# A 64-step pipeline with expert batches in its gaps: gathers, scatters, exponentials and turning transfers in another order

## Chip, cores and metric

The kernel runs on one core of a Trainium2 chip. The metric is device time in microseconds (us). Before the change it is 3637.26 us, the median of three runs (3636.36 to 3643.18). Differences under about 0.2% cannot be told from none.

## What is computed

Sixteen sequences of 256 tokens with 128 channels pass a prologue (modulated layer normalisation, a wavelet-like attention) and then four transformer layers, which take nearly all the time. Cut to what matters, one layer is:

```
h = _rms(x, ln1_w[l])
q, k, v = h @ wq, h @ wk, h @ wv              # 16 query heads, 4 key/value heads of 64
q = q * c + _rot_half(q) * sn                  # k likewise
attn = softmax(q k^T / 8 + causal_bias);  x = clip(x + (attn v) @ wo, -100, 100)
h = _rms(x, ln2_w[l])
logits = h @ wr;  two best of 8 experts per token, weights comb
x = clip(x + sum_e comb_e * (silu(h @ wg[e]) * (h @ wu[e])) @ wd[e], -100, 100)
```

All inputs and outputs are float32.

## The kernel before

The prologue ends near 230 us. Then one loop passes 66 times, `it` from -1 to 64. Pass `it` is one sequence of one layer (layer `it // 16`, sequence `it % 16`), and three sequences are in work in it: the *coming* one (`it + 1`) is normalised and projected, the *present* one (`it`) does its attention in four groups of four heads, called q = 0 to 3, and the *old* one (`it - 1`) finishes groups 2 and 3, its output projection and its routing. All engines run this loop in an order written out by hand, each its own instructions, and meet at semaphores; no engine passes an instruction that waits.

The experts work on batches of eight sequences. Routing sorts token rows into a DRAM buffer (`rows_in`), 20 pairs of tiles are fetched with their experts' weights, multiplied and put back (`rows_out`), and sixteen passes later the next layer's pass gathers them. The 42 half steps of a batch lie in eight numbered places of the following passes (`half_step_places`), so of eight steps of the loop, counted from one `low_h` (L1560) to the next, five have expert work in all places, one in some and two in none. I call the first *full* steps. The last batch runs alone at the end.

What the change touches, by engine:

- POOL: `gather` (L1250) issues four indirect DMAs that fetch the coming sequence's expert rows, `scatter` (L1274) four that send the old one's rows; `normalise` (L1283) multiplies the exponentials by the inverse sums; `rope_adds` (L1300) adds the two halves of the rotation; `root` (L1256, L1258) makes the inverse root mean square.
- DVE: `combine` (L1537, L1541) adds the gathered rows to x, and everything of the new layer starts from it; `rope` (L1546) multiplies the projections by tables; `mask_and_max` (L1566, L1568, L1572), `invert` (L1577), `copy_o` (L1581); `low_rows` and `low_gated` (L1658, L1669) make low parts for the experts and free the PSUM banks that the tensor engine takes next.
- ACT: `exps` (L1049, eight instructions a group), `copy_probs` (L1056), `copy_v` (L1060), `square_rows` and `square_routed` (L1070), `scale_rows` (L1082), `copy_routed` (L1098).
- SP: `turn_halves` (L626) moves each projection's halves to the other half's partitions, 20 DMAs of 64 KB a pass.
- PE: `attend` transposes a group's probabilities (L778) and weighs the values with them (L796, L798); `turn_h` (L811) starts the coming sequence. PSUM has three rings of banks, and the ring that `weigh` (in `attend`) uses is shared with the experts' transposes: its bank comes free when `low_rows` has run.

## Time and profile before

| | |
|---|---|
| median of three runs | 3637.26 us |
| profiled execution | 3633.08 us, span 3631.3 us |
| busy share of the span | PE 75%, DVE 62%, ACT 56%, POOL 51% |
| mean granted clock of TensorE | 0.894 |

No engine is busy all the time: the loop's length comes from chains that pass from engine to engine, so a row's start time and the wait in brackets behind it matter more than the sums. In a timeline row the numbers are start and length in us, and the bracket holds the idle time before the row and what ended it.

### The profile page before, as it was taken

What the parts mean: (1) busy time and instruction counts of PE and PEld (TensorE: products, weight loads), DVE (VectorE), ACT (ScalarE), POOL (GpSimd) and SP (SyncE); (2) the same over time, 40 slices, a digit from 0 to 9 for tenths busy, and PEclk for the clock granted to TensorE, in tenths of its full rate; (3) what the DMA queues carried; (4) which work ended last, traced back from release to release, by engine and by line L of the source; (5) the groups of instructions that cost most, each with busy time, mean ns of one, the idle gap of its engine ahead of it and who ended that gap; (6) DMA issues with size and microseconds to landing.
All of it is one profiled execution on the core that took longest, in us unless ns stands there. A gap on an engine that the chain in (4) does not pass through costs nothing.

```text
span 3631.3 us, 67188 instructions
## 1 busy us (share of the span) xinstructions
PE 2710.9 (75%) x20406; PEld 2150.5 (59%) x20406; DVE 2249.1 (62%) x8164; ACT 2016.7 (56%) x7080; POOL 1860.8 (51%) x1662
## 2 busy tenths in 40 slices
PE   5227677888778887888778877888788887888573
PEld 2225555666566665666556665666566665766462
DVE  5775556666566666766666666666666656666343
ACT  3126665665556666666656665665656665565321
POOL 0025555444565566545565556554655555555413
PEclk9559988999889998999999999999999989999665
DMA  9112222555246643554256633564256623553374
GB/s 375 69 50 66 66 68 64 165 175 153 70 130 195 198 127 96 172 169 142 64 165 195 197 97 97 184 187 119 72 173 202 205 72 96 172 176 109 116 250 138
DMA packets 327989, 511.67 MB, mean 141 GB/s; under 512 B 56352, under 2 KB 175680, under 8 KB 327104
## 3 DMA queue, kind: packets, MB, share of 16 engines
q1 hardware_dynamic: 311248, 473.79, 42.4%
q0 software_dynamic: 16384, 33.59, 2.9%
q8 instruction: 167, 2.74, 0.3%
q14 instruction: 190, 1.56, 0.1%
HBM read 316.58 MB, written 106.69 MB: 117 GB/s over the span
## 4 chain that ended last, share of the span: by engine, by line
PE 38%; ACT 16%; DVE 15%; POOL 13%; SPq 8%; issue 6%; DMA 5%; POOLq 0%; another core or an unknown queue 0%; DVEq 0%
ACT arena L1049 9%; PE psum L778 6%; PE psum L796 6%; SPq L626 5%; POOL rows_in L1274 5%; POOL arena L1283 4%; DVE arena L1546 3%; PE psum L846 3%; DMA arena<-arena 3%; PE psum L798 3%; DVE arena L1568 2%; PE psum L753 2%; PE psum L896 2%; POOL arena L1300 2%; PE psum L897 2%
## 5 line engine op out<-in xcount | busy, mean ns | idle before, releaser
L1049 ACT ACTIVATE arena<-arena 128x128 f32<-128x128 f32 (+1 forms) x2048 | 900.9, 445 | 47.8 <-DVE arena L1572 40.1
L1283 POOL TENSOR_TENSOR arena<-arena 128x512 f32<-128x512 f32 (+1 forms) x512 | 743.9, 1477 | 247.4 <-DVE arena L1577 245.0
L778 PE MATMUL psum<-arena 128*128 128x128 f32 x3072 | 507.7, 307 | 393.1 <-POOL arena L1283 186.1
L1300 POOL TENSOR_TENSOR arena<-arena 128x512 f32<-128x512 f32 x320 | 409.7, 1281 | 573.0 <-DMA arena<-arena 572.8
L778 PEld LDWEIGHTS psum<-arena 128*128 128x128 f32 x3072 | 366.6, 153 | 514.5 <-ACT arena L1056 247.1
L1056 ACT COPY arena<-psum 128x384 f32<-128x384 f32 x1024 | 451.0, 480 | 290.1 <-PE psum L778 272.5
L1581 DVE COPY arena<-psum 128x512 f32<-128x512 f32 x256 | 176.5, 690 | 585.6 <-PE psum L798 502.7
L753 PE MATMUL psum<-arena 64*128 64x128 f32 (+1 forms) x4096 | 437.2, 354 | 11.7 <-POOL arena L1300 4.7
L1568 DVE CUSTOM_DVE_ANT_0 arena<-psum,arena 128x256 f32<-128x256 f32 x1024 | 430.5, 420 | 0.0
L1546 DVE TENSOR_TENSOR arena<-psum,arena 128x512 f32<-128x512 f32 x640 | 390.5, 677 | 7.2 <-POOL arena L1300 4.3
L1049 ACT ACTIVATION_READ_ACCUMULATOR arena<-arena 128x1 f32 x2048 | 389.5, 190 | 0.0
L796 PE MATMUL psum<-arena 128*64 128x256 f32 x2048 | 375.6, 450 | 14.5 <-DVE xT_lo L1658 12.7
L753 PEld LDWEIGHTS psum<-arena 64*128 64x128 f32 x4096 | 311.1, 197 | 59.7 <-issue 30.3
L1566 DVE CUSTOM_DVE_ANT_0 arena<-psum,arena 128x128 f32<-128x128 f32 x1024 | 294.3, 287 | 36.9 <-PE psum L753 20.9
L1274 POOL DMA_INDIRECT rows_in<-arena x256 | 256.3, 1001 | 76.9 <-issue 69.1
L826 PE MATMUL psum<-h_hi,wqk_hi 128*128 128x256 f32 x640 | 206.2, 322 | 65.6 <-DVE arena L1568 63.8
L1131 ACT ACTIVATE arena<-psum 128x512 f32<-128x512 f32 x160 | 95.5, 597 | 272.8 <-PE psum L898 227.3
L846 PE MATMUL psum<-arena 128*128 128x128 f32 x2048 | 240.8, 275 | 6.9 <-issue 6.8
L846 PEld LDWEIGHTS psum<-arena 128*128 128x128 f32 x2048 | 233.8, 191 | 14.1 <-issue 13.9
L1664 DVE SCALAR_TENSOR_TENSOR arena<-arena,psum 128x512 f32<-128x512 f32 x160 | 109.9, 687 | 192.3 <-ACT arena L1131 148.7
L798 PEld LDWEIGHTS psum<-arena 128*64 128x64 f32 x2048 | 167.4, 157 | 101.8 <-issue 42.1
L798 PE MATMUL psum<-arena 128*64 128x128 f32 x2048 | 222.6, 299 | 0.0
(199 smaller groups left out, 5583.8 us busy)
## 6 DMA issues: line engine op xcount, KB each, us to landing
gu<-gu_kept SPq DMA_DIRECT2D x320, 512.0 KB
arena<-arena SPq DMA_DIRECT2D x1280, 64.0 KB, 2.0
wd<-wd_kept SPq DMA_DIRECT2D x320, 256.0 KB
arena<-rows_in SPq DMA_DIRECT2D x320, 64.0 KB
rows_out<-arena SPq DMA_DIRECT2D x320, 64.0 KB
rows_in<-arena SPq DMA_DIRECT2D x34, 512.0 KB, 7.2
rows_out<-arena SPq DMA_DIRECT2D x34, 512.0 KB, 6.4
gu_kept<-w_hi SPq DMA_DIRECT2D x32, 256.0 KB
```

The costliest lines, as they stand in the source:

```text
L753: return T.matmul(psum[:, s_bank(("head", it, q, i)), cols], QKT[par][r, 2 + 2 * q + i // 2, rows * P:(rows + 1) * P], QKT[par][r, q // 2, ...
L778: mm = T.transpose(psum[:, t_bank(key), j * P:(j + 1) * P], probs[:, q, i, j * P:(j + 1) * P], ident)
L796: return T.matmul(psum[r, bank, c0:c0 + S], v[:, 0, kv], pt[:, 0:S], start=True, stop=False, skip_group_check=True)
L798: return T.matmul(psum[r, bank, c0 + P:c0 + S], v[:, 1, kv], pt[:, S:S + P], start=False, stop=True, skip_group_check=True)
L846: mm = T.matmul(psum[:, s_bank(("out", it)), t * P:(t + 1) * P], oT[:, c, t * P:(t + 1) * P], wo[:, c, :], start=(c == 0), stop=(c == NH / ...
L1049: ins = A.activation(a, a, ACT.Exp, bias=negmax[:, q, k:k + 1], accum_out=rowsum[:, q, k:k + 1])
L1056: A.copy(probsT[:, 4 * (q % 2) + i, :], psum[:, t_bank(key), 0:3 * P]).then_inc(sem("t_free"), 1)
L1274: G.indirect_dma_start(rows_in[b % 2], bass.IndirectOffsetOnAxis(place_of[:, it % B * ST + t, j:j + 1], 0), z2[:, it % 2, t, :], None).the ...
L1283: ins = G.tensor_tensor(a, a, r[:, :, t:t + 1].broadcast_to([P, 4, P * (t + 1)]), ALU.mult)
L1300: G.tensor_tensor(QKT[it % 2][:, 2 * u:2 * u + 2, :].rearrange("p a b -> p (a b)"), own_part[:, k, :], turned_part[:, k, :], ALU.add).then ...
L1546: return V.tensor_tensor(dst.rearrange("p (i s) -> p i s", i=2), psum[:, s_bank(("qk", it, u)), :].rearrange("p (i s) -> p i s", i=2), tab ...
L1568: V.tensor_tensor_reduce(probs[:, q, i, P:3 * P], psum[:, s_bank(key), P:3 * P], mask, SCALE, -3.0e38, ALU.add, ALU.max, rowmax[:, q, 2 * ...
```

## The change

Five things are done. The gather for pass `it + 2` is issued at the end of pass `it`, behind the last rotation adds, where it was issued behind `normalise(it - 1, 3)` of the pass after; the scatter of the old sequence, which stood at that end, is put into the next pass behind `normalise(…, 3)` and `root`. DVE runs `combine` right behind `invert(it - 1, 3)`, and ACT squares and scales the new rows earlier. ACT runs each group of exponentials directly behind a group of copies. The columns of the projection weights are laid out so that a rotation's two halves sit on neighbouring partitions; the turning then takes four transfers of 64 partitions a pass (two for units 0 to 2, two for units 3 and 4). One expert half step moves from place 7 to place 6 of a neighbouring pass.

```
 turn_halves:
-                for u in units:
-                    s_was_read(sp, ("qk", it, u))
-                    for r in range(4):
-                        sp.dma_start(turned_part[there:there + 32, k, :], to_turn[here:here + 32, k, :])
+                s_was_read(sp, ("qk", it, units[-1]))
+                for r in range(2):
+                    sp.dma_start(turned_part[1 - r:P:2, us, :], to_turn[r:P:2, us, :])
 POOL:
                 if old:
                     normalise(it - 1, 3)
-                if coming and it + 1 >= B:
-                    gather(it + 1)
-                if now:
-                    normalise(it, 0)
                 if coming:
                     root(it + 1)
+                if it >= 2:
+                    scatter(it - 2)
+                if now:
+                    normalise(it, 0)
...
                     rope_adds(it + 1, range(N_QK1, N_QK))
-                if old:
-                    scatter(it - 1)
+                if B <= it + 2 < NIT:
+                    gather(it + 2)
 DVE:
                     mask_and_max(it, 0)
                 if old:
                     invert(it - 1, 3)
+                if coming and it + 1 >= B:
+                    combine(it + 1)
                 place(it, 0)
...
                 place(it, 2)
-                if coming and it + 1 >= B:
-                    combine(it + 1)
 ACT:
                     copy_probs(it - 1, 2)
+                if coming:
+                    square_rows(it + 1)
+                if now:
+                    exps(it, 0)
                 place(it, 1)
-                if now:
-                    exps(it, 0)
                 if old:
                     copy_probs(it - 1, 3)
-                if now:
-                    copy_v(it)
-                place(it, 2)
                 if now:
                     exps(it, 1)
+                    copy_v(it)
                 if coming:
-                    square_rows(it + 1)
+                    scale_rows(it + 1)
+                place(it, 2)
...
                     round_piece(it)
+                    exps(it, 2)
                 if old:
                     copy_routed(it - 1)
...
                 place(it, 5)
-                if now:
-                    exps(it, 2)
```

On POOL, where one pass ends and the next begins (a pass of layers 1 to 3), before: the two last rotation adds (L1300), the scatter (L1274), `normalise` of group 3 (L1283), the gather (L1250), `normalise` of group 0, `root`.

```order
L1300 TENSOR_TENSOR arena<-arena 128x512 [waits turned_in1]
L1274 DMA rows_in<-arena 17408x128 [waits place_ready]
L1274 DMA rows_in<-arena 17408x128 x3
L1283 TENSOR_TENSOR arena<-arena 128x4x128 [waits rinv_ready]
L1283 TENSOR_TENSOR arena<-arena 128x4x256
L1250 DMA arena<-rows_out,arena 128x128 [waits x_ready]
L1250 DMA arena<-rows_out,arena 128x128 x3
```

The same place after the change (L1320 is the add, L1272 the gather, L1305 `normalise`, L1278 and L1280 `root`, L1296 the scatter).

```order
L1320 TENSOR_TENSOR arena<-arena 128x512 [waits turned_in3]
L1320 TENSOR_TENSOR arena<-arena 128x512
L1272 DMA arena<-rows_out,arena 128x128 [waits x_ready]
L1272 DMA arena<-rows_out,arena 128x128 x3
L1305 TENSOR_TENSOR arena<-arena 128x4x128 [waits rinv_ready]
L1305 TENSOR_TENSOR arena<-arena 128x4x256
L1278 TENSOR_SCALAR arena<-arena 128x2 [waits ms_ready]
L1280 TENSOR_TENSOR arena<-arena 128x2 [waits ms_safe]
L1296 DMA rows_in<-arena 17408x128 [waits place_ready]
L1296 DMA rows_in<-arena 17408x128 x3
```

Gather and scatter have changed places around `normalise` of group 3. The gather still stands behind the last rotation adds.

On DVE at the start of a full pass, before: the last maximum of group 0 (L1572), `invert` of group 3 (L1577), `low_rows` and `low_gated` (L1658, L1669), the first `copy_o` (L1581) and the experts' `gate` (L1664, L1665). `combine` (L1537) follows some 25 instructions later.

```order
L1572 TENSOR_SCALAR arena<-arena 128x8 [waits s_free]
L1577 RECIPROCAL arena<-arena 128x8 [waits exp_done]
L1658 SCALAR_TENSOR_TENSOR xT_lo<-psum,arena,xT_hi 128x256 [waits xT_hi_ready]
L1669 TENSOR_TENSOR hh_lo<-psum,hh_hi 128x512 [waits hh_hi_ready]
L1581 COPY arena<-psum 128x512 [waits u_full]
L1664 SCALAR_TENSOR_TENSOR arena<-arena,psum 128x512 [waits th_ready]
L1665 TENSOR_TENSOR arena<-arena,psum 128x512 [waits dve_step]
```

The same place after the change (L1592 the last maximum of group 0, L1597 `invert`, L1558 and L1562 `combine`, L1678 and L1689 `low_rows` and `low_gated`, L1601 `copy_o`).

```order
L1592 TENSOR_SCALAR arena<-arena 128x8 [waits s_free]
L1597 RECIPROCAL arena<-arena 128x8 [waits exp_done]
L1558 SCALAR_TENSOR_TENSOR arena<-arena 128x128 [waits rows_back]
L1558 SCALAR_TENSOR_TENSOR arena<-arena 128x128
L1558 SCALAR_TENSOR_TENSOR arena<-arena 128x128 [waits dve_step]
L1558 SCALAR_TENSOR_TENSOR arena<-arena 128x128
L1562 TENSOR_SCALAR arena<-arena 128x256 [waits dve_step]
L1678 SCALAR_TENSOR_TENSOR xT_lo<-psum,arena,xT_hi 128x256 [waits xT_hi_ready]
L1689 TENSOR_TENSOR hh_lo<-psum,hh_hi 128x512 [waits hh_hi_ready]
L1601 COPY arena<-psum 128x512 [waits u_full]
```

`combine`, with its wait for the gathered rows, has come to stand in front of `low_rows`, `low_gated` and the first `copy_o` of the pass.

On ACT in the same part of a pass, before: the copies of group 2 (L1056), the experts' tanh and their result's copy (L1131, L1140), then the exponentials of group 0 (L1049).

```order
L1056 COPY arena<-psum 128x384 [waits t_full] x4
L1131 ACTIVATE arena<-psum 128x512 [waits u_full]
L1140 ACTIVATE arena<-psum 128x256 [waits y_rows_out1,t_full]
L1049 ACTIVATE arena<-arena 128x128 [waits negmax_ready]
L1049 ACTIVATE arena<-arena 128x256
```

After: the copies of group 2 (L1063), the squares of the new rows (L1077), which wait for `combine`, and behind them the exponentials of group 0 (L1055).

```order
L1063 COPY arena<-psum 128x384 [waits t_full] x4
L1077 ACTIVATE arena<-arena 128x128 [waits x_ready]
L1077 ACTIVATE arena<-arena 128x128
L1055 ACTIVATE arena<-arena 128x128 [waits negmax_ready]
L1055 ACTIVATE arena<-arena 128x256
```

ACT now meets the wait `x_ready` before group 0's exponentials; in both versions the copies of group 3 stand behind these.

## Rows read from the trace of the kernel before

**Rows 1.** The page's part 4: the chain that ended last, by line.
```profile
ACT arena L1049 9%; PE psum L778 6%; PE psum L796 6%; SPq L626 5%; POOL rows_in L1274 5%; POOL arena L1283 4%; DVE arena L1546 3%; PE psum L846 3%; DMA arena<-arena 3%; PE psum L798 3%; DVE arena L1568 2%; PE psum L753 2%; PE psum L896 2%; POOL arena L1300 2%; PE psum L897 2%
```
**Rows 2.** Timeline of DVE: starts of L1560, `low_h` (start, length, engine, line, operation).
```profile
915.51 0.42 DVE L1560 TENSOR_TENSOR h_lo<-arena,h_hi 128x256 fp32r<-128x256 f32 x1 [1.93 <-ACT arena L1066]
...
1612.78 0.43 DVE L1560 TENSOR_TENSOR h_lo<-arena,h_hi 128x256 fp32r<-128x256 f32 x1 [1.54 <-ACT arena L1066]
...
1665.28 0.42 DVE L1560 TENSOR_TENSOR h_lo<-arena,h_hi 128x256 fp32r<-128x256 f32 x1 [1.54 <-ACT arena L1066]
...
3322.43 0.43 DVE L1560 TENSOR_TENSOR h_lo<-arena,h_hi 128x256 fp32r<-128x256 f32 x1 [1.68 <-ACT arena L1066]
```
**Rows 3.** Timeline of DVE in the full step from 1612.78 on.
```profile
1629.97 2.47 DVE L1546 TENSOR_TENSOR arena<-psum,arena 128x512 f32<-128x512 f32 x4
...
1639.31 0.20 DVE L1577 RECIPROCAL arena<-arena 128x8 f32<-128x8 f32 x1 [0.55 <-ACT arena L1049]
1639.67 0.48 DVE L1658 SCALAR_TENSOR_TENSOR xT_lo<-psum,arena,xT_hi 128x256 fp32r<-128x256 f32 x1 [0.16 <-ACT xT_hi L1126]
```
**Rows 4.** Timeline of POOL in the same step: last add, first and last gather.
```profile
1639.97 1.27 POOL L1300 TENSOR_TENSOR arena<-arena 128x512 f32<-128x512 f32 x1 [1.92 <-DMA arena<-arena]
...
1649.44 1.01 POOL L1250 DMA_INDIRECT arena<-rows_out,arena  x1 [0.16 <-issue]
...
1653.26 0.94 POOL L1250 DMA_INDIRECT arena<-rows_out,arena  x1 [0.30 <-issue]
```
**Rows 5.** Timeline of PE in the same step.
```profile
1641.74 1.12 PE L796 MATMUL psum<-arena 128*64 128x256 f32 x4
...
1649.33 0.88 PE L778 MATMUL psum<-arena 128*128 128x128 f32 x6 [0.28 <-POOL arena L1283]
1651.88 0.92 PE L778 MATMUL psum<-arena 128*128 128x128 f32 x6 [1.67 <-ACT arena L1056]
...
1663.93 0.33 PE L811 MATMUL psum<-arena 128*128 128x128 f32 x1 [1.05 <-ACT arena L1082]
```
**Rows 6.** Timeline of POOL and DVE: last gather of a pass and its `combine`, twice.
```profile
1401.66 0.94 POOL L1250 DMA_INDIRECT arena<-rows_out,arena  x1 [0.30 <-issue]
...
1404.23 2.37 DVE L1537 SCALAR_TENSOR_TENSOR arena<-arena 128x128 f32<-128x128 f32 x4 [0.15 <-DMA arena<-rows_out,arena]
...
1844.80 0.94 POOL L1250 DMA_INDIRECT arena<-rows_out,arena  x1 [0.30 <-issue]
...
1851.37 1.27 DVE L1537 SCALAR_TENSOR_TENSOR arena<-arena 128x128 f32<-128x128 f32 x4 [4.04 <-DMA arena<-rows_out,arena]
```
**Rows 7.** ACT: `exps` of one group in the chain of waits, and `copy_routed`.
```profile
1615.83 0.48 ACT L1098 ACTIVATE arena<-psum,arena 128x256 f32<-128x256 f32 x1 [2.04 <-PE psum L855]
...
1711.63 3.50 ACT arena L1049 x16
```
**Rows 8.** Timeline of SP in the full step, and the page's part 6 on two transfers.
```profile
1632.85 4.95 SPq L626 DMA_DIRECT2D arena<-arena  x8
...
arena<-arena SPq DMA_DIRECT2D x1280, 64.0 KB, 2.0
...
x_kept<-arena SPq DMA_DIRECT2D x2, 1024.0 KB, 3.9
```
**Rows 9.** A step without expert work, layer 1: POOL's last add, PE.
```profile
1787.09 1.28 POOL L1300 TENSOR_TENSOR arena<-arena 128x512 f32<-128x512 f32 x1 [0.79 <-DMA arena<-arena]
...
1796.46 3.01 PE L778 MATMUL psum<-arena 128*128 128x128 f32 x12 [4.05 <-POOL arena L1283]
...
1809.50 0.44 PE L811 MATMUL psum<-arena 128*128 128x128 f32 x2 [2.75 <-ACT arena L1082]
```
**Rows 10.** Timeline of PE in a step of layer 0: `attend` of group 3.
```profile
507.01 2.66 PE L778 MATMUL psum<-arena 128*128 128x128 f32 x12 [4.50 <-POOL arena L1283]
```
**Rows 11.** Stretches: length, busy (count) of PE, PEld, DVE, ACT, POOL; PEclk, DMA, GB/s.
```profile
1641.70:1644.40 2.70, 2.70 (x17) 1.67 (x16) 0.00 (x0) 0.48 (x1) 2.09 (x3) 0.52 0.82 273
1652.70:1654.20 1.50, 1.50 (x18) 0.99 (x17) 0.00 (x0) 0.63 (x2) 1.20 (x2) 1.00 0.85 317
```

More of the change, by code:

```diff
@@ L111, in half_step_places @@
         for u, places in ((1, (4, 5, 6, 7)), (2, range(8)), (3, range(8)), (4, range(8)),
-                          (5, (0, 1, 2, 3, 4, 5, 7)), (6, (0, 1, 2, 3, 4, 5, 7))):
+                          (5, range(8)), (6, range(6))):
             for p in places:
@@ L342, in bass_program @@
         tiles = arena.take(2).bitcast(U32)
-        ROPE_RING = 3
         dead_at_end = arena.at
-        own_part = arena.take(ROPE_RING, 512)
-        to_turn = arena.take(ROPE_RING, 512)
-        turned_part = arena.take(ROPE_RING, 512)
+        to_turn = arena.take(N_QK, 512)
+        turned_part = arena.take(N_QK, 512)
         QKT = [arena.take(2 + NH // 2, S) for _ in range(2)]
@@ L618, in turn_halves @@
             def turn_halves(it, units):
-                for u in units:
-                    n = 5 * it + u
-                    k = n % ROPE_RING
-                    s_was_read(sp, ("qk", it, u))
-                    for r in range(4):
-                        here, there = r * 32, (r ^ 1) * 32
-                        sp.dma_start(turned_part[there:there + 32, k, :], to_turn[here:here + 32, k, :]) \
-                            .then_inc(sem(f"turned_in{k}"), 16)
+                s_was_read(sp, ("qk", it, units[-1]))
+                us = slice(units[0], units[-1] + 1)
+                for r in range(2):
+                    sp.dma_start(turned_part[1 - r:P:2, us, :], to_turn[r:P:2, us, :]) \
+                        .then_inc(sem(f"turned_in{units[0]}"), 16)
             phase_done(sp, 0)
-            turn_halves(0, range(N_QK))
+            turn_halves(0, range(N_QK1))
+            turn_halves(0, range(N_QK1, N_QK))
             for it in range(NIT):
@@ L1042, in _, with exps @@
             A.copy(wqk_hi, wqk).then_inc(sem("wqk_hi_ready"), 1)
-            def exps(it, q):
+            def exps(it, q, heads=range(4)):
                 act.wait_ge(sem("negmax_ready"), 4 * it + q + 1)
-                for k in range(8):
+                for k in range(2 * heads[0], 2 * heads[-1] + 2):
                     i, t = k // 2, k % 2
@@ L1153, in moe, with moe_end @@
                         open_gate(g)
-                    if m > 0:
-                        copy_y(g - 1)
+            def moe_end(b, hs):
+                if hs % 2 == 1 and hs > 1:
+                    copy_y(b * PT + hs // 2 - 1)
             def place(it, p):
@@ L1159, in place, with place_end @@
                     moe(*half_steps[it, p])
+            def place_end(it, p):
+                if (it, p) in half_steps:
+                    moe_end(*half_steps[it, p])
             for it in range(-1, NIT + 1):
@@ L1163, in _ @@
                 place(it, 0)
+                place_end(it, 0)
                 if old:
                     copy_probs(it - 1, 2)
-                place(it, 1)
+                if coming:
+                    square_rows(it + 1)
                 if now:
                     exps(it, 0)
+                place(it, 1)
+                place_end(it, 1)
                 if old:
@@ L1171, in _ @@
                 if now:
+                    exps(it, 1)
                     copy_v(it)
-                place(it, 2)
-                if now:
-                    exps(it, 1)
-                if coming:
-                    square_rows(it + 1)
-                place(it, 3)
                 if coming:
                     scale_rows(it + 1)
+                place(it, 2)
+                place_end(it, 2)
+                place(it, 3)
+                place_end(it, 3)
                 if old:
@@ L1196, in _ @@
                 place(it, 5)
-                if now:
-                    exps(it, 2)
+                place_end(it, 5)
                 place(it, 6)
+                place_end(it, 6)
                 if old:
@@ L1205, in _ @@
                     copy_ranks(it - 1)
+                if now:
+                    exps(it, 3, range(2))
                 place(it, 7)
                 if now:
-                    exps(it, 3)
+                    exps(it, 3, range(2, 4))
+                place_end(it, 7)
             for hs in range(HS):
                 moe(NB - 1, hs)
+                moe_end(NB - 1, hs)
         @block.gpsimd
@@ L1294, in rope_adds @@
             def rope_adds(it, units):
+                pool.wait_ge(sem(f"turned_in{units[0]}"), 32 * (it + 1))
                 for u in units:
[L1297 to L1301 removed]
+                    G.tensor_tensor(keys_and_queries(it, u), keys_and_queries(it, u), turned_part[:, u, :], ALU.add) \
+                        .then_inc(sem("rope_done"), 1)
             for it in range(-1, NIT + 1):
@@ L1323, in _ @@
                     rope_adds(it + 1, range(N_QK1, N_QK))
-                if old:
-                    scatter(it - 1)
+                if B <= it + 2 < NIT:
+                    gather(it + 2)
+            scatter(NIT - 1)
             for s in range(B):
@@ L1775 @@
     given["ln2_T"] = np.asarray(inputs["L0_ffn_ln2_w"]).T
-    wq, wk = (head_blocks(np.asarray(inputs[n])) for n in ("L0_ffn_wq", "L0_ffn_wk"))
+    wq, wk = (halves_in_turn(head_blocks(np.asarray(inputs[n]))) for n in ("L0_ffn_wq", "L0_ffn_wk"))
     wo = np.asarray(inputs["L0_ffn_wo"])
```

33 lines of the change are left out of this document (17 added, 16 removed).

## The prediction

> **What bounds the kernel now.** I read the chain of waits first. It is spread over all engines, with no line above 9%, and two of its pieces are the change's targets: the scatter's issues on POOL and the turning transfers on SP's queue, 5% each [rows 1]. So no engine is the bound; a step of the loop is as long as its longest chain of hand-overs. Then I read the starts of `low_h`, one in each step, for the length of a step: 48 steps lie between 915.51 and 3322.43, 50.1 us on average, and the full step I follow below takes 52.5 us [rows 2]. These 48 are the steps in which rows are gathered and combined: 30 are full, 18 have little or no expert work. Last I read the timelines of one full step and one without expert work, engine by engine.
>
> What the reader is to see in the full step: DVE has inverted group 3 at 1639.51 and goes straight on with `low_rows` [rows 3]; POOL ends the last rotation add only at 1641.24, and its first gather is issued at 1649.44, behind the scatter and group 3's normalisation [rows 4]; PE weighs group 2 at 1641.74, as soon as `low_rows` has freed its bank, and comes to group 3 at 1649.33, having waited 0.28 us for POOL [rows 3, 5]. There the combine runs late in the pass and rarely waits for its rows.
>
> **The wait that the change adds.** The gather now stands behind the last rotation add, and the combine in front of `low_rows`. DVE will reach the combine at about 1639.5 in this step's times, while POOL has not even begun to issue the gather. Queued on DVE behind that wait are `low_rows`, `low_gated`, `copy_o`, `gate` and the maxima of group 1; PE needs the first of these to weigh group 2, and then the experts' gate and the scores of group 1 are queued behind it on PE. ACT waits as well, with the squares in front of group 0's exponentials. Step by step:
>
> - The last add's end. Group 2's exponentials now stand in front of `copy_routed` and the copies of group 0. A group takes 3.50 us, and ACT's idle 2.04 us before `copy_routed` cannot take them in, since the maxima are only ready at its end [rows 7]. The rotation multiplies come later by something between 0 and 3.5 us; following the rows I take 1.5, because PE and DVE have slack of their own on that way. Against it stand the transfers. Now eight issues take 4.95 us, the last lands 2.0 us later, and the last add starts at 1639.97, 7.5 us after the multiplies' end at 1632.44 [rows 3, 4, 8]. Afterwards there are two issues of 0.62 us, a landing between 2.0 us (64 KB) and 3.9 us (1024 KB) [rows 8], of which I take 3.0, and one add of 1.3 us before the last: 5.5 us, 2.0 sooner. Together the last add ends at 1640.7 instead of 1641.24.
> - The gather: 0.2 us and four issues, 1649.44 to 1654.20, 5.0 us together [rows 4]. They end at 1645.7.
> - The landing. Where the combine waited for its rows, it started 1.6 us after the last issue's end (1402.60 to 1404.23) at best and 5.6 us after it (1845.74 to 1851.37) at worst [rows 6]. In a full step the DMA engines are busy at 0.82 to 0.85 [rows 11], so I take 4.0: 1649.7.
> - The combine takes 1.27 us, its clip some 0.3, `low_rows` 0.48 [rows 3, 6]. PE weighs group 2 at 1651.8 instead of 1641.74: 10.1 us later.
>
> The Trainium skill, in Perfetto Trace Analysis, section DMA Instruction — SWDGE (GPSIMD), says that the profiler ends such an instruction when the last descriptor is written, not when the data has moved. The trace agrees: the combine's 1.6 to 5.6 us behind the last issue are that gap [rows 6]. Whoever reads POOL's rows alone misses the landing; the sum by POOL's rows alone is the third rival below.
>
> **What comes back.** Group 3 is normalised long before PE gets to it: the 0.28 us go. Group 0's exponentials no longer stand in front of group 3's copies: the 1.67 us go. The rows are scaled long before `turn_h`: the 1.05 us go [rows 5]. That is 3.0 us, and a full step gets longer by 10.1 - 3.0 = 7.1, taken as 7. With the landing's two ends it is 4.7 to 8.7.
>
> **Steps of layers 1 to 3 with little or no expert work.** The last add ends at 1788.37 [rows 9]; the exponentials cost 1.5 to 2, and the transfers give at most 0.8 there (the wait in front of that add), so it ends 1.5 later, then 5.0 of gather, 1.6 of landing as the DMA is quiet, 2.7 of combine (2.37 and the clip [rows 6]), 0.6 of squares and 3.5 of group 0's exponentials, and only then ACT copies group 3: 1803.3. Now it copies the first half a block after 1796.46, at about 1797.4 [rows 9]. That is 5.9 later. Of the 2.75 us that PE waits before `turn_h` [rows 9] I give back 1.9, because the output projection ends no earlier. Net 4.0, between 2 and 6.
>
> **Layer 0** has no gather. In its steps PE waits 4.50 us for group 3's normalisation, behind the scatter [rows 10]; that wait goes, with 1.9 before `turn_h` as above, and group 2's exponentials cost 1.5: 4.9 gained in 7 steps, about 34. Three steps at the start gain about 2.7 each, and the five full ones 2.7 (1.67 + 1.05): 22 together. Layer 0 gains 56, between 45 and 70.
>
> The scatter's new place, the half step moved from place 7 to 6 and the single late scatter at the end cost nothing: POOL has over 4 us of slack in front of `normalise` of group 0, which is needed a third of a step later. That cover is not lost, since everything behind the combine is late as well. The freed SP queue (8 us a step) is worth nothing while DVE waits.
>
> **The sum.** 30 x 7 = 210, 18 x 4 = 72, less 56: 226 us. The profiled execution took 3633.1, which gives 3859; the runs' median lies 4 above it, so I predict 3863.
>
> On the transfers, the Trainium skill (DMA: Bandwidth & Descriptors, section Anatomy of one DMA — SWDGE (gpsimd) path) gives 2.0 us plus the bytes at 436 GB/s. By it 256 KB land after 2.6 us where I took 3.0, an estimate that would take 0.4 us from each step, 20 us in all; the rows agree at 64 KB with 2.0 and, for 1024 KB, with 3.9 against its 4.4.
>
> **Rivals.**
>
> 1. The rows are there in time (the other side). If DVE came to the combine 10 us or more after the last add, nothing would wait: full steps would gain the 3.0 us, the quiet ones of layers 1 to 3 the 1.9, and layer 0 its 56: 30 x 3 + 18 x 1.9 + 56 = 180, 3457 us. For it speaks that DVE idles 38% of the span, and that a gather issued earlier looks like a gather that arrives earlier. Against it stands the order on POOL: the gather has passed only group 3's normalisation, while the combine has passed nearly a third of DVE's pass. The point that decides is DVE's 1639.5 against POOL's 1641.24, and it would have to turn round by more than 10 us. 10%.
> 2. The clock goes down on top. PE would idle some 10 us in each full step. In the stretch from 1641.7 the granted clock was 0.52, that is mostly 1.2 GHz, where 1.00 is 2.4 GHz [rows 11]. If PE ran at the lower level until group 3's start, the 4.7 us from 1644.4 to 1649.05 would take up to twice as long: 4.7 x 30 = 140, 4003 us. Against it: in the step shown the clock was back at 1.00 shortly after. The Trainium skill (TensorE: Matmul & The Clock Gate, section HAM oscillation — how this bites in real kernels) warns of waits that come once in every round of a loop; the trace shows the lower level in one such place. 12%.
> 3. The landing costs next to nothing, since DMAs issued earlier on an emptier queue may land at once. By POOL's rows alone full steps would cost 7.1 - 4.0, taken as 3, and quiet ones 2.4: 90 + 43 - 56 = 77, 3714 us. Against it are the landings of 4 and more [rows 6]. 12%.
> 4. The change doesn't do what it says: the four transfers land no sooner than the twenty, and the other moves cancel out, 3637 us. 3%.
>
> My forecast has the remaining 63%, with a range of its own from 3770 to 3950.
>
> **How the numbers follow.** The low end takes the landing at 1.6 (4.7 a full step), 2 a quiet one and 70 for layer 0: 141 + 36 - 70 = 107, 3744. The high end takes 8.7 and 1.5 for the clock, 6 and 45: 306 + 108 - 45 = 369, 4006. I give 3740 to 3990, which leaves out rival 1, rival 4 and the upper part of rival 2. Slower by over 0.2%, the smallest difference that can be told from none: forecast and rivals 2 and 3, 87%; faster 10%, the same 3%.
>
> **What would show it.** In the profile after, DVE's combine (L1558) waits for the DMA from `rows_out` in all 48 steps, 8 to 12 us each, 400 to 500 us together, where L1537 now waits in some steps only. PE's largest waits are at L796 or the experts' matmuls for DVE's `low_rows`. The waits in front of `turn_h` are gone, and so is most of POOL's waiting for turned halves. Full steps of layers 1 to 3 take 58 to 61 us, steps of layer 0 without experts about 40. I am wrong if the combine's waits stay under 150 us, or if full steps stay at 53.

## The result and the profile after

The changed kernel takes 3923.64 us (median of 8 runs, 3911.34 to 3934.35) where the kernel before takes 3637.12 (8 runs): 1.0783 times as long, 95% interval 1.0763 to 1.0804. I had said 3863 with 3740 to 3990, slower. The direction and the range hold; the sum is 61 us short. The profiled execution took 3924.05 us, with a span of 3922.3.

Rows of the page after: part 1 (busy time, share, instructions of each engine) and the first line of part 4 (the chain that ended last, by engine).

```profile
PE 2788.2 (71%) x20406; PEld 2213.5 (56%) x20406; DVE 2220.2 (57%) x8164; ACT 2007.8 (51%) x7080; POOL 1853.9 (47%) x1662
...
PE 38%; DVE 21%; ACT 15%; POOL 8%; DMA 8%; issue 5%; SPq 3%; another core or an unknown queue 0%; POOLq 0%; DVEq 0%
```

The work is the same; every engine has a smaller share of a longer span. The largest waits that are new, from the list of waits after (engine and line, what it waited for, us in total, times, longest):

```profile
ACT arena L1077 <- DVE arena L1562: 380.0, 48, 10.3
...
DVE arena L1558 <- DMA arena<-rows_out,arena: 302.5, 48, 9.5
...
PE psum L802 <- DVE xT_lo L1678: 251.3, 30, 11.0
...
PE psum L784 <- ACT arena L1105: 158.3, 63, 3.3
```

As forecast, the combine (now L1558) waits for the gathered rows in all 48 steps and the tensor engine waits behind it for `low_rows` in all 30 full steps. The last row I had not forecast: 63 times PE waits for `copy_routed` (L1105), in front of which group 2's exponentials now stand; before, PE waited for it once, 0.2 us. The wait in front of `turn_h` ([rows 5], 1.05 us) is gone: 199.0 us in 64 pieces before, 72.0 in 2 now, with 65.6 of either in one piece at the start.

One full step, the counterpart of [rows 2 to 5], on VectorE (`low_h`, `invert` of group 3, the combine, `low_rows`, the next `low_h`):

```profile
1688.41 0.42 DVE L1580 TENSOR_TENSOR h_lo<-arena,h_hi 128x256 fp32r<-128x256 f32 x1 [0.90 <-ACT arena L1073]
...
1720.09 0.19 DVE L1597 RECIPROCAL arena<-arena 128x8 f32<-128x8 f32 x1
1726.97 1.26 DVE L1558 SCALAR_TENSOR_TENSOR arena<-arena 128x128 f32<-128x128 f32 x4 [6.68 <-DMA arena<-rows_out,arena]
1728.48 0.48 DVE L1678 SCALAR_TENSOR_TENSOR xT_lo<-psum,arena,xT_hi 128x256 fp32r<-128x256 f32 x1
...
1750.03 0.43 DVE L1580 TENSOR_TENSOR h_lo<-arena,h_hi 128x256 fp32r<-128x256 f32 x1 [0.90 <-ACT arena L1073]
```

and the chain of waits through the same step (start, length, engine and line; L1055 the exponentials, L1567 the rotation multiplies, L631 the transfers, L1320 the adds, L1272 the gathers, L802 weighing group 2), with POOL's last gather beneath:

```profile
1691.29 3.62 ACT arena L1055 x16
1694.91 0.36 ACT arena L1105
...
1710.91 2.48 DVE arena L1567 x4
1713.41 0.50 SPq L631
1713.96 2.40 DMA arena<-arena
1716.42 2.51 POOL arena L1320 x2
1719.10 1.08 POOL arena L1272
...
1723.00 3.94 DMA arena<-rows_out,arena
1726.97 0.62 DVE arena L1558 x2
...
1729.01 1.12 PE psum L802 x4
```

```profile
1723.00 0.94 POOL L1272 DMA_INDIRECT arena<-rows_out,arena  x1 [0.30 <-issue]
```

The reader is to see the forecast's chain link by link: the multiplies end at 1713.39, the adds 5.5 us later at 1718.93 (I had 6.8: 5.5 to the start of the last add, and its own 1.3), the gather's issues 5.0 later at 1723.94 (5.0), the rows 3.0 later (4.0), PE at group 2 another 2.0 later (2.1). And at its head a link that I had priced at 1.5: sixteen instructions of group 2's exponentials, 3.62 us, all on the chain. This step is one of the longer ones, 61.6 us where the full steps take 59.9 on average; what makes them so is told under the rivals.

Mean length of a step in us (from one `low_h` to the next, one profiled execution each) in all kernels of this study, by what stands in the step, with the number of such steps; the three steps at the start are left out. The kernels are told below:

| kernel | time, us | layer 0, no experts (7) | layer 0, full (5) | layers 1-3: full (30) | half (6) | none (12) |
|---|---|---|---|---|---|---|
| before | 3637 | 44.4 | 52.4 | 52.7 | 47.7 | 45.1 |
| after | 3924 | 42.3 | 52.9 | 59.9 | 51.1 | 51.1 |
| A | 3756 | 42.7 | 53.8 | 56.7 | 46.7 | 46.9 |
| B | 3694 | 37.0 | 49.8 | 56.8 | 48.1 | 46.4 |
| C | 3769 | 42.2 | 54.2 | 55.5 | 51.4 | 48.0 |
| D | 3651 | 36.9 | 49.7 | 55.9 | 48.1 | 45.7 |
| E | 3647 | 44.8 | 53.0 | 53.4 | 48.4 | 45.0 |
| F | 3842 | 47.7 | 55.2 | 56.4 | 48.1 | 48.5 |
| G | 3467 | 36.2 | 49.0 | 51.7 | 44.3 | 42.4 |
| H | 3564 | 40.5 | 51.9 | 52.6 | 45.7 | 44.7 |
| I | 3602 | 36.5 | 49.6 | 56.5 | 43.2 | 41.9 |
| J | 3635 | 36.4 | 48.3 | 55.6 | 47.9 | 46.1 |
| K | 3495 | 37.8 | 50.6 | 51.9 | 44.5 | 43.4 |
| L | 3629 | 36.4 | 49.1 | 57.8 | 43.1 | 41.9 |

### The profile page after: what moved, and what is told of

It is laid out like the page before. It is cut to its first block, busy times and chain, and to the rows that moved or that the text cites. A ratio compares the mean times of both kernels' runs of the same rounds, so it can differ in the third digit from the quotient of the medians.

```text
span 3922.3 us, 66162 instructions
## 1 busy us (share of the span) xinstructions
PE 2788.2 (71%) x20406; PEld 2213.5 (56%) x20406; DVE 2220.2 (57%) x8164; ACT 2007.8 (51%) x7080; POOL 1853.9 (47%) x1662
## 4 chain that ended last, share of the span: by engine, by line
PE 38%; DVE 21%; ACT 15%; POOL 8%; DMA 8%; issue 5%; SPq 3%; another core or an unknown queue 0%; POOLq 0%; DVEq 0%
ACT arena L1055 9%; PE psum L802 7%; PE psum L784 6%; PE psum L852 6%; DVE arena L1588 4%; DMA arena<-rows_out,arena 4%; POOL arena L1272 4%; DMA arena<-arena 3%; POOL arena L1320 3%; PE psum L804 3%; DVE arena L1567 3%; PE psum L759 3%; DVE arena L1586 2%; DVE arena L1558 2%; PE psum L841 2%
## 5 line engine op out<-in xcount | busy, mean ns | idle before, releaser
L1305 POOL TENSOR_TENSOR arena<-arena 128x512 f32<-128x512 f32 (+1 forms) x512 | 743.6, 1475 | 604.5 <-DVE arena L1597 602.9
L1055 ACT ACTIVATE arena<-arena 128x128 f32<-128x128 f32 (+1 forms) x2048 | 901.8, 444 | 107.6 <-DVE arena L1592 107.5
L784 PE MATMUL psum<-arena 128*128 128x128 f32 x3072 | 532.2, 314 | 455.7 <-ACT arena L1063 201.1
L784 PEld LDWEIGHTS psum<-arena 128*128 128x128 f32 x3072 | 377.4, 156 | 585.6 <-ACT arena L1063 267.5
L1063 ACT COPY arena<-psum 128x384 f32<-128x384 f32 x1024 | 450.9, 480 | 339.9 <-PE psum L784 316.8
L1320 POOL TENSOR_TENSOR arena<-arena 128x512 f32<-128x512 f32 x320 | 399.6, 1275 | 430.8 <-DMA arena<-arena 430.8
L802 PE MATMUL psum<-arena 128*64 128x256 f32 x2048 | 419.7, 497 | 251.3 <-DVE xT_lo L1678 251.3
L1601 DVE COPY arena<-psum 128x512 f32<-128x512 f32 x256 | 176.9, 691 | 563.3 <-PE psum L804 546.8
L759 PE MATMUL psum<-arena 64*128 64x128 f32 (+1 forms) x4096 | 419.1, 344 | 5.9 <-POOL arena L1320 5.5
L1567 DVE TENSOR_TENSOR arena<-psum,arena 128x512 f32<-128x512 f32 x640 | 389.7, 676 | 1.9 <-PE psum L834 1.8
L1055 ACT ACTIVATION_READ_ACCUMULATOR arena<-arena 128x1 f32 x2048 | 387.3, 189 | 0.0
L759 PEld LDWEIGHTS psum<-arena 64*128 64x128 f32 x4096 | 301.1, 193 | 48.6 <-issue 20.4
L1077 ACT ACTIVATE arena<-arena 128x128 f32<-128x128 f32 x256 | 76.6, 301 | 472.0 <-DVE arena L1562 380.0
L802 PEld LDWEIGHTS psum<-arena 128*64 128x64 f32 x2048 | 141.8, 170 | 310.8 <-DVE xT_lo L1678 259.1
L1296 POOL DMA_INDIRECT rows_in<-arena x256 | 255.7, 999 | 76.9 <-issue 71.0
L1558 DVE SCALAR_TENSOR_TENSOR arena<-arena 128x128 f32<-128x128 f32 x192 | 89.9, 509 | 304.2 <-DMA arena<-rows_out,arena 302.5
L804 PEld LDWEIGHTS psum<-arena 128*64 128x64 f32 x2048 | 185.1, 174 | 123.6 <-issue 78.8
L804 PE MATMUL psum<-arena 128*64 128x128 f32 x2048 | 246.4, 327 | 0.0
L852 PE MATMUL psum<-arena 128*128 128x128 f32 x2048 | 239.9, 275 | 8.8 <-issue 8.6
```

The lines of the kernel that those rows point to most:

```text
L759: return T.matmul(psum[:, s_bank(("head", it, q, i)), cols], QKT[par][r, 2 + 2 * q + i // 2, rows * P:(rows + 1) * P], QKT[par][r, q // 2, ...
L784: mm = T.transpose(psum[:, t_bank(key), j * P:(j + 1) * P], probs[:, q, i, j * P:(j + 1) * P], ident)
L802: return T.matmul(psum[r, bank, c0:c0 + S], v[:, 0, kv], pt[:, 0:S], start=True, stop=False, skip_group_check=True)
L804: return T.matmul(psum[r, bank, c0 + P:c0 + S], v[:, 1, kv], pt[:, S:S + P], start=False, stop=True, skip_group_check=True)
L852: mm = T.matmul(psum[:, s_bank(("out", it)), t * P:(t + 1) * P], oT[:, c, t * P:(t + 1) * P], wo[:, c, :], start=(c == 0), stop=(c == NH / ...
L1055: ins = A.activation(a, a, ACT.Exp, bias=negmax[:, q, k:k + 1], accum_out=rowsum[:, q, k:k + 1])
```

## The experiments

Theory 1 was the prediction's: the combine's wait carries the loss. The rival that the new wait for L1105 suggested: group 2's exponentials carry it. A third: the clock.

**A: the combine, the squares and the root back in their old places** (the diff shows VectorE; ScalarE's `square_rows` and `scale_rows` go back behind places 2 and 3, GpSimd's `root` behind `normalise(it, 0)`).

```
-                if coming and it + 1 >= B:
-                    combine(it + 1)
                 place(it, 0)
...
                 place(it, 2)
+                if coming and it + 1 >= B:
+                    combine(it + 1)
```

> The changed kernel, with the combine back behind place 2 on VectorE, the squares and the scaling of its rows back behind places 2 and 3 on ScalarE, and their root back behind group 0's normalisation on GpSimd. The gather keeps its new place, so nothing waits for it any more. Theory 1 (the wait of the combine in front of low_rows carries the loss of layers 1 to 3): the combine's waits fall from 302 us to under 30, full steps fall from 59.9 us to 53 to 54, and the time to about 3640 us (3590 to 3690). Theory 2 (ScalarE's order, group 2's exponentials in front of the copies, carries it): the steps stay at 57 or more, 3820 us or more. Theory 3 (TensorE's lower clock carries it): the granted clock, 0.844 in the changed kernel, goes back to 0.89, and the time falls by clearly more than the waits, below 3600.

Measured 3755.61 us, 1.0323 of before [1.0290, 1.0356]: 168 less than the changed kernel. No wait for the rows is left, yet full steps take 56.7 us. None of the three theories hits; the wait alone doesn't carry the loss. TensorE, with the same instructions, is busy 2868 us, 157 more than in the kernel before (2711), at a mean granted clock of 0.855: the third theory's time is missed, but the clock isn't excluded. Besides, in 27 of the 30 full steps VectorE's first `copy_o` starts late, and the trace names no releaser:

```profile
1624.45 0.69 DVE L1601 COPY arena<-psum 128x512 f32<-128x512 f32 x1 [3.72 <-remote]
```

These waits are 105 us of the chain that ended last; the last section comes back to them.

**B: group 2's exponentials alone back behind place 5.**

```
                     round_piece(it)
-                    exps(it, 2)
...
                 place_end(it, 5)
+                if now:
+                    exps(it, 2)
```

> The changed kernel, with group 2's exponentials alone back behind place 5 on ScalarE. Theory 1: layers 1 to 3 keep their loss; the last rotation add comes 1.5 to 3 us sooner, and so does all behind it; the combine's waits stay at 250 us or more, and layer 0, which has no combine, shows the price of the exponentials' place: its quiet steps fall from 42.3 us to about 40. About 3830 us (3780 to 3880). Theory 2: the loss goes with this edit alone: 3700 us or less.

Measured 3694.28, 1.0168 [1.0138, 1.0197]: 229 less, the rival's number. The combine still waits 307 us, as theory 1 said, but layer 0, which has no combine, gets 5.4 us a step without experts, not 2.3. That is more than the 3.6 us of the moved group: PE's busy time falls as well, by 2.7 us in such a step and by 131 us in all (2788 to 2658).

**C: the gather early; D: C and B together.**

```
                     rope_adds(it + 1, range(N_QK1))
+                if B <= it + 2 < NIT and (it + 2) % HB != 0:
+                    gather(it + 2)
                 if now:
                     normalise(it, 2)
```

> The changed kernel, with the gather half a step's third further forward: on GpSimd between the first rotation adds and group 2's normalisation, where it idled 7.90 us in the full step read (at a batch's first sequence, whose rows are not yet written there, it stays where it is). Theory 1: the combine's waits fall from 302 us to under 60 (what is left is at the batches' first sequences), full steps to 53 to 54 us, the time to about 3645 us (3590 to 3700). Theory 2: 3820 us or more. Theory 3: below 3600, with the clock at 0.89 or more.

> The early gather and group 2's exponentials behind place 5 together. Theory 1 with a price of the exponentials' place of 1.5 to 4 us in a step: both gains add, about 3540 us (3470 to 3620), faster than the kernel before. Theory 2: the same as with the exponentials alone moved back. If the two edits hide each other, it is no more than 30 us faster than the better of the two.

C takes 3769.01, 1.0376 [1.0336, 1.0416]; D 3650.82, 1.0042 [1.0024, 1.0059]. In C the combine's wait is down to 38.9 us, as meant, but the time falls by 155 where theory 1 wanted 279; with the exponentials back (B to D) the same edit is worth only 43. So the two overlap; D's 3540 is missed by far. And something else costs: D still stands above the kernel before, although its layer 0 is quicker by 7.5 us in a step without experts. In both kernels the combine's four instructions, now beside GpSimd's `normalise`, take 3.52 us in most steps (1.27 in [rows 6]).

**E: before, with the four transfers alone** (buffers, tables and weights as in the change).

```
-                    for r in range(4):
...
+                for r in range(2):
+                    sp.dma_start(turned_part[1 - r:P:2, us, :], to_turn[r:P:2, us, :]) \
```

> The kernel before, with the four turning transfers a sequence (and the tables, weights and buffers that they need) and nothing else of the change. Theory 1 (the transfers are hidden but for the wait in front of the last add): SyncE issues four where it issued twenty, GpSimd's wait for turned halves falls from 573 us to 400 or less, but the step's end hangs on other hand-overs: 3620 us (3590 to 3640). Theory 2 (the transfers carry part of the gain that the changed kernel shows once its losses are undone): 3580 or less.

Measured 3647.14, 1.0014 [0.9996, 1.0032]: no change, which is theory 1's account, 7 us above its range. GpSimd's wait for turned halves fell from 573 to 411 us and nothing came of it.

**F: before, with group 2's exponentials alone moved.**

```
                     round_piece(it)
+                if now:
+                    exps(it, 2)
...
                 place(it, 5)
-                if now:
-                    exps(it, 2)
```

> The kernel before, with group 2's exponentials alone moved in front of copy_routed. Theory 1 (the price is the place's own): as in the changed kernel, where moving them back took 5.4 us from layer 0's quiet steps, 3.1 to 3.2 from full steps and 4.7 from quiet ones of layers 1 to 3: 63 steps by 3.1 to 5, some 230 us slower, 3865 us (3790 to 3900). Theory 2 (the price arises only with the rest of the change in place): 3690 us or less.

Measured 3841.95, 1.0565 [1.0511, 1.0619]: theory 1, 201 us from this one move. The chain of waits in a step of layer 0 without experts shows why (L1568 the maxima of group 2, L1049 its exponentials, L1098 `copy_routed`, L778 and L1056 the turning of group 0 and its copies):

```profile
444.48 0.36 DVE arena L1568 x2
445.07 3.63 ACT arena L1049 x16
448.70 0.36 ACT arena L1098
449.11 0.56 PE psum L778 x3
449.69 0.49 ACT arena L1056
```

The maxima are ready no sooner than before, so the whole group is inserted in front of `copy_routed`, and PE can't turn group 0 on until that has emptied its bank. In the steps without experts PE's busy time grows by 1.0 to 1.3 us of the 3.3 to 3.4, in the full ones by 2.7 of 3.8: there part of the price is PE's own work at the lower clock.

**G: A's and B's edits together.**

```
-                    exps(it, 2)
...
-                if coming and it + 1 >= B:
-                    combine(it + 1)
...
+                    combine(it + 1)
```

> The changed kernel, with both parts undone that cost the most apart: the combine, the squares and the scaling of its rows back in their old places, and group 2's exponentials back behind place 5. Left of the change are the transfers, the gather a step ahead, the scatter behind the normalisation and the smaller moves on ScalarE. Theory 1 (the two losses add): 3924 - 168 - 229 = 3527 us (3480 to 3580), faster than the kernel before by 2 to 4%. Theory 2 (they hide each other, as the early gather and the exponentials did): 3620 us or more. Theory 3 (the scatter in front of group 0's normalisation costs what the rest gives): full steps of layers 1 to 3 stay above 54 us.

Measured 3467.41, 0.9525 [0.9487, 0.9563]: below theory 1's range, and faster than both kernels, by 4.75% than the one before. The losses more than add: 456 us together, 397 apart. All step kinds are shorter than before. This is the version to keep.

**H: before, with GpSimd's order alone.**

```
-                if coming and it + 1 >= B:
-                    gather(it + 1)
+                if it >= 2:
+                    scatter(it - 2)
                 if now:
                     normalise(it, 0)
...
-                    scatter(it - 1)
+                if B <= it + 2 < NIT:
+                    gather(it + 2)
```

> The kernel before, with GpSimd's order alone: the scatter of the sequence before behind group 3's normalisation, the gather behind the last rotation adds, and the half step moved from place 7 to 6 that the gather needs. Theory 1 (layer 0's gain and the quiet steps' come from group 3 no longer waiting for the scatter): layer 0's quiet steps fall from 44.4 us to 39 to 40, quiet steps of layers 1 to 3 from 45.1 to about 42, full steps by 0 to 1: 7 x 5 + 12 x 3 + 6 x 2 + 30 x 0.5 + some 15 = about 115, 3520 us (3470 to 3570). Theory 2 (the scatter's 4.9 us in front of group 0's normalisation cost as much as they gave): 3610 or more.

Measured 3564.01, 0.9785 [0.9745, 0.9824]: theory 1, a gain of 77 us, if less than the 115 I gave; full steps gain nothing.

**L: G with VectorE's combine alone in front again; I: the same with the early gather.** The diff is A's on VectorE, turned round; I has C's as well.

```
+                if coming and it + 1 >= B:
+                    combine(it + 1)
                 place(it, 0)
...
-                if coming and it + 1 >= B:
-                    combine(it + 1)
```

> Against the 3467 us of the kernel with both parts undone: VectorE's combine alone put in front of low_rows again, with the squares, the scaling and their root in their old places; the gather stays behind the last rotation adds. Theory 1 (as the prediction had it: VectorE waits for rows that are not back): the combine waits 250 to 350 us, and nearly all of the 227 us that lie between 3467 and the 3694 of the kernel with only the exponentials moved back come from this one move: 3650 us or more. Theory 2 (ScalarE's squares in front of group 0's exponentials carry it): 3560 or less.

> The same, with the gather early, between the first rotation adds and group 2's normalisation, so that the rows are back. Theory 1 (the wait is the loss): within 30 us of the 3467. Theory 2 (the combine's own 1.6 to 2.7 us in front of low_rows, each step, on the path): 48 x 1.6 to 2.7 = 75 to 130 more, 3540 to 3600. Theory 3 (neither, ScalarE's squares): also near 3467, and the 3651 of the kernel with early gather and old exponentials are then all ScalarE's and GpSimd's order.

L takes 3628.72, 0.9982 [0.9961, 1.0002]; I takes 3602.21, 0.9908 [0.9879, 0.9938]. So putting the combine in front costs 161 us with the rows late, all in full steps (51.7 to 57.8), and the squares, their scaling and their root in front cost the other 66 of B. L's wait is theory 1's; its time falls short of that theory's 3650. With the early gather and the rows there it still costs 135, at the end of I's theory 2. The waits, of L and then of I:

```profile
DVE arena L1559 <- DMA arena<-rows_out,arena: 311.7, 48, 9.9
...
PE psum L802 <- DVE xT_lo L1679: 275.7, 49, 10.9
```

```profile
DVE arena L1561 <- DMA arena<-rows_out,arena: 47.3, 6, 9.9
...
PE psum L802 <- DVE xT_lo L1681: 64.9, 40, 3.8
```

The wait went, and most of the time did not come back. In I's full step VectorE and GpSimd show where part of it stays (`invert` of group 3, the combine, its clip, `low_rows`; then `normalise` of group 3):

```profile
1570.54 0.20 DVE L1600 RECIPROCAL arena<-arena 128x8 f32<-128x8 f32 x1
1570.65 3.52 DVE L1561 SCALAR_TENSOR_TENSOR arena<-arena 128x128 f32<-128x128 f32 x4
1574.21 0.29 DVE L1565 TENSOR_SCALAR arena<-arena 128x256 f32<-128x256 f32 x1
1574.42 0.48 DVE L1681 SCALAR_TENSOR_TENSOR xT_lo<-psum,arena,xT_hi 128x256 fp32r<-128x256 f32 x1
```

```profile
1570.82 2.95 POOL L1306 TENSOR_TENSOR arena<-arena 128x512 f32<-128x512 f32 x2 [5.48 <-DVE arena L1600]
```

The combine's four instructions take 3.52 us, not 1.26: its place directly behind `invert` is where GpSimd normalises the same group. That is 3.52 + 0.29 in front of `low_rows`. The rest lies ahead of the combine: `invert` of group 3 comes 30.3 us behind `low_h` in I, where it came at 26.2 in L and at 26.0 in G (means of the full steps). So `low_rows` comes at 34.2 in I, 35.4 in L and 26.1 in G, and the 7 us of waiting that went were for the most part paid again, about 4 of them by the early gather and 2 by the longer combine. The 4.9 us by which I's full steps exceed G's can't be divided between the two: G with the early gather alone was not run.

**J: D with the root behind `normalise(it, 0)`; K: H with ScalarE's smaller moves** (G without the transfers; `place_end` copies an expert result that `place` copied before).

```
-                if coming:
-                    root(it + 1)
                 if it >= 2:
                     scatter(it - 2)
                 if now:
                     normalise(it, 0)
+                if coming:
+                    root(it + 1)
```

```
-                place(it, 1)
                 if now:
                     exps(it, 0)
+                place(it, 1)
+                place_end(it, 1)
...
                 if now:
+                    exps(it, 1)
                     copy_v(it)
```

> The kernel with the early gather and the exponentials moved back (3651 us), with the root of the rows' squares back behind group 0's normalisation on GpSimd. Theory 1 (GpSimd waits there for ScalarE's squares, 296 us in layers 1 to 3, and group 0's normalisation and the scatter behind it come late): 3590 us or less. Theory 2 (GpSimd has slack there): 3651 within 25 us.

> The kernel before with GpSimd's new order (3564 us) and ScalarE's smaller moves (groups 0 and 1 of the exponentials each one place sooner, group 3's in two halves, the experts' y behind group 3's or group 2's copies), without the four transfers. It differs from the kernel of 3467 us by the transfers alone. Theory 1 (the transfers are worth nothing, as by themselves): 3467 within 20 us, and ScalarE's moves are worth the 97. Theory 2 (the transfers are worth something once GpSimd's and ScalarE's orders let the adds be late): 3500 to 3564.

J takes 3635.44, 0.9993 [0.9976, 1.0011]: 15 us less than D, theory 2: GpSimd has slack there. The 296 us that I had named are its wait at the other root, `root_routed`, which did not move; at the root that did, D waits 77 us in layers 1 to 3. I and J differ by ScalarE's squares and scaling alone, 33 us. K takes 3495.11, 0.9611 [0.9574, 0.9648], just under theory 2's range: ScalarE's small moves are worth 69 us on top of H, the transfers 28 more (K to G); by the ratios to the kernel before, timed anew beside each, 63 and 31. Alone the transfers were worth nothing; behind the other two orders they are on the way.

## Why the prediction came out as it did

Right, by its own steps: the order of arrival (VectorE at the combine before the gather is issued); the gather's issues and the last two microseconds to PE's weighing, each to 0.1 us; the waits in front of `turn_h` gone, and with them those in front of group 3 (1.67 us before, 0.24 in the step shown); full steps 59.9 where 58 to 61 was said, 30 x 7.28 = 218 us where the sum had 210. That the full steps came so near is luck in part. On average over the 30 the combine starts 36.6 us behind `low_h`, and I had 36.9 (1649.7 - 1612.78); but the multiplies end 1.9 us later than I said, and the two links behind them are 0.8 and 1.4 us shorter. And the clock, which the sum left out, is in the 59.9. Wrong were four sizes, the first of which is the one that matters.

1. *Group 2's exponentials in front of `copy_routed`*: "I take 1.5", between 0 and 3.5. In full steps `copy_routed` starts 6.4 us behind `low_h`, 3.4 before, and PE waits 2.3 us for it in each; the multiplies end 2.5 us later than before in 17 of these steps and 5.5 in the other 13, in which the clock comes on top (below). Undone from the changed kernel (B) the exponentials give back 5.4 us in layer 0's steps without experts, 3.1 in its full ones, 3.2 and 4.7 in layers 1 to 3; alone on the kernel before (F) they cost 3.8 in full steps, 3.3 to 3.4 in those without experts, 2.8 in layer 0's full ones and only 0.4 in half ones. The upper bound was nearer than the value taken: "PE and DVE have slack of their own on that way" was not checked against the bank that `copy_routed` empties. This is where layer 0's gain went. It measures 16 (3 x 1.45 + 7 x 2.06 - 5 x 0.52) where I gave 56; with the exponentials back (B) it is 77. Without a price for them my numbers were 6.4 us for a step without experts and 2.7 for a full one; B has 7.4 and 2.6. So the gains were sized about right and the price was wrong, and in the five full steps the sum had left it out altogether. The steps of layers 1 to 3 with little or no expert work are the same case, 5.1 us longer on average (6 x 3.42 + 12 x 5.99 = 92 us) where I gave 4 (72): with layer 0's 40 that is nearly all of the 61 us.
2. *From the multiplies' end to the last add's*: 5.9 us on average, not 6.8. In the step shown the last transfer lands 2.4 us after its issue begins, and one issue of 0.5 us stands in front; I took 3.0 behind two issues. The last add then ends 29.0 us behind `low_h` (30.5 in the step shown), not 27.9; before it was 28.0.
3. *The landing*: 2.6 us on average, from 1.5 to 3.6, not 4.0.
4. *The combine's waits*: 302 us where 400 to 500 was said; 6.6 us in a full step where the sum's times give 10.2 (1639.5 to 1649.7). I let VectorE reach the combine at the same point as before; the exponentials delay VectorE as well (`invert` of group 3 comes 29.8 us behind `low_h` on average, 26.0 before). Without that delay (B and L) the combine still waits 307 and 312 us, since the last add comes sooner too, 25.6 and 25.9 us behind `low_h`. Price 1 was on both sides of the wait.

The wait is on the chain in every full step, but its undoing shows that it isn't all of the loss: A gives back 168 of 287 us. As a ladder, full steps go from 52.7 (before) to 51.7 (G, everything but the three moves), 57.8 (L, combine in front), 56.8 (B, squares, scaling and root in front), 59.9 (after, exponentials); steps without experts from 45.1 to 42.4, 41.9, 46.4, 51.1. The second and the last rung are one move each. Full steps lose by the combine's place and then by the exponentials, steps without experts by ScalarE's two moves (squares and exponentials), and layer 0 by the exponentials.

The rivals. The rows are not there in time, so the first falls; C, D and I measured 3602 or more with the rows there, nothing like its 3457.

The second, the clock, came in part, and mostly in another place than I looked at. The two full steps followed, before and after, each with 351 of PE's matmuls; then two stretches of the one after (columns as in [rows 11]):

```profile
1612.78:1665.28 52.50, 44.44 (x351) 35.82 (x349) 34.20 (x130) 32.87 (x115) 27.75 (x26) 0.96 0.57 177
```

```profile
1688.41:1750.03 61.62, 48.73 (x351) 39.52 (x351) 33.50 (x130) 32.90 (x115) 27.66 (x26) 0.83 0.44 150
1695.65:1705.89 10.24, 9.68 (x43) 7.37 (x41) 3.82 (x15) 2.92 (x7) 3.72 (x3) 0.50 0.19 78
1722.96:1733.20 10.24, 4.19 (x19) 2.84 (x20) 3.20 (x8) 4.20 (x20) 6.88 (x7) 0.50 0.18 55
```

PE is busy 4.3 us longer for the same work, at a granted clock of 0.83 instead of 0.96. Behind the combine's wait little of that is lost: group 2 was weighed at 0.52 before too [rows 11], and from there to group 3 PE takes 5.0 us instead of 4.6. The rest lies behind the new wait for `copy_routed`: PE stood still 2.2 us and then ran at 0.50, the lower level, for 10.2 us, nearly all of them busy. From the second half of group 0's transposes to the next scores it takes 9.9 us instead of 6.3. A lower level for over 8 us between 5 and 22 us behind `low_h` is found in 13 full steps of the changed kernel, which take 61.5 us where the other 17 take 58.8, and in 16, 6 and 8 of A, C and F; in none of the kernels with the exponentials in their old place. So the exponentials' price in full steps holds the clock's, an estimated 13 x 2.7 = 35 us, where the rival had 140 for the other place. Over the whole run PE is busy 77 us longer (2711 to 2788) and the mean granted clock is 0.844 instead of 0.894; no run changed the clock alone.

The third, a landing near zero, is out with 2.6 us, and the fourth with the time. The cost of nothing for GpSimd's new order holds: alone (H) it makes no kind of step longer, and layer 0's steps without experts gain 3.9 us, of the 4.5 that the sum counted for that wait.

## What to carry to other kernels

An instruction group moved forward in an in-order queue can cost most of its duration to everything that it passes, unless its own input is ready and the engine idles just there; start from the upper bound when that input arrives only at the end of the idle time that was to hide it, and ask what the wait does to the clock of the engine behind it (here 2.5 us became 5.5 in 13 of 30 steps). When a change bundles moves, price each on each engine and look at the stretch that only some of them touch (here layer 0): it shows which price is wrong. Undo the parts singly and together, since two costs on the same chain hide each other (C and D) or add to more than their sum (G), and keep what is left: here the change without the combine in front and without group 2's move is 4.75% faster than the original.

## What the runs showed of the hardware

VectorE's combine depends on what GpSimd does beside it. In L, 13 combines that ran beside nothing but gather or scatter issues took 1.26 to 1.29 us; in the kernel before, 36 with GpSimd's arithmetic idle took 1.25 to 1.27 and the 12 beside it 2.3 to 2.5 [rows 6]; in I all 48 ran beside `normalise`, and 42 of them took 3.52 or 3.53, the other six 2.3 to 2.5, while `normalise` itself took 2.95 instead of 2.91. The Trainium skill, in SBUF — State Buffer, section SBUF: two separate sides, says that a VectorE operation with two inputs in SBUF and a GpSimd operation that reads SBUF exclude each other, each holding the shared ports for a whole instruction. The runs agree: 1.26 us of work and 2.9 us of GpSimd's lie in a stretch of 3.5, for the most part one after the other, and VectorE is the one that waits.

One thing stays open. While GpSimd issues the four gathers, an engine that waits for PE can stand idle 3 to 4.6 us and start 1.7 to 2.0 us after the start of the last issue, and the trace names no releaser. In full steps this is VectorE's first `copy_o` in A (27 steps) and G (16), and one of ScalarE's instructions, mostly the copy of group 1, in C (7), D (26), I (25) and J (27):

```profile
1559.59 0.86 ACT L1063 COPY arena<-psum 128x384 f32<-128x384 f32 x2 [3.10 <-remote]
```

PE's record of the transposes that this copy waits for ends at 1556.97, 2.6 us before. The changed kernel, B and L, in which the combine waits for the gather, show no such wait in full steps. It lies on the chain, with 63 us in G's full steps and 62 in I's: G's 14 full steps without it take 50.8 us, the 16 with it 52.5. So the early gather of C, D and I is not a pure test of the combine's wait, and even the version to keep still pays for its gather.
